# Softmax denominators of a gated cross-attention: a running tally of the probabilities on GpSimd, summed over keys once per half sequence

## The chip, the cores and the metric

One core of a Trainium2 chip runs the whole kernel as one program. The metric is device time in microseconds; the kernel before has a median of 2828.05 us over three runs (2824.18 to 2844.19). TensorE (PE in the profile) multiplies, VectorE (DVE), ScalarE (ACT) and GpSimd (POOL) work element by element, and SyncE (SP) issues nearly all DMAs from its queue. GpSimd's work in this stage reads and writes SBUF alone.

## What is computed

A cross-attention block with a geometric bias, then a mixture of experts. The change touches the attention alone, for 8 sequences of 512 rows, 16 heads of 64:

```python
g = relu(einsum('bnmd,hd->bhnm', emb, Wg) + bg)        # emb: sin and cos of box distances
a = einsum('bhqd,bhkd->bhqk', q, k) / sqrt(64)
mn = softmax(log(clip(g, 1e-06)) + a, axis=-1)          # = max(g, 1e-6) * exp(a), divided by its sum over keys
out = einsum('bhqk,bhkd->bqhd', mn, v).reshape(b, nq, H * D_V) @ Wo.T + bo
x = x + tanh(g_xattn) * out
```

The kernel works with unnormalized probabilities `prob = max(g, 1e-6) * exp(a - max)`, accumulates `prob` times V and the sum of `prob` over the keys, and divides at the end.

## The kernel before

`attend` cuts each sequence into two halves of 256 queries (`RQ`), and each half into four **units** w = 0 to 3, one for each block of 128 keys. A unit's 16 heads make four quads. `prob` is laid out keys by (heads, queries): 128 partitions, 16 x 256 columns; there are two buffers, for even and odd units. All 64 units run in one order, written out by hand for each engine in a function `step(u)`; there is no scheduler, and every engine goes through its own queue in order. In step u:

- **PE** runs four chunks c = 0 to 3. A chunk is `geometry(u, c)` (L1060, L1064, the bias g for 64 queries, all heads), `values(u-1, c)` (L1078: quad c of the last unit times V; L1083: the sums over keys, four matmuls with a block of ones that take 32 output rows each) and `scores(u+1, c)` (L1040, L1044: quad c of the next unit).
- **DVE** does after each chunk's geometry `multiply(u, c)` (L946: max with 1e-6, times exp, out of PSUM into `prob`), then `accumulate(u-1, c)` (L953/L955 add V's product out of PSUM into `acc`, L960/L962 add the sums into `acc_s`), then a third of `fractions(u+2)` (L925, L929, L933; three chunks c = 1 to 3), and at the end `clip(u+3)` (L917).
- **ACT** does the last quad's Exp of unit u, then for unit u+1 `waves` (L862, L864, L867: the sines and cosines, into `feat`), Ln for u+2 (L852) and the first three quads' Exp of u+1 (L858), with a table load ahead of each kind.
- **POOL** does `distances(u+3)` (L815, L821, L824): three kinds of tensor_tensor.
- **SP** issues z, values, keys, centres, (at w = 0) the queries and maxima of the half after, and then `relabel(u+1)` (L713): eight DMAs that move `feat` into `raw`, which `geometry(u+1)` reads. They wait for the second sine. Since a queue is in order, whatever stands before them in SP's queue holds them up.

The **tail** of half r runs inside the four units of half r+1. At w = 0 SP, behind the eight raw DMAs, issues `gather_sums` (L718: 4 DMAs, `acc_s` into `sums`, once the last add is done). At w = 1, c = 1 DVE takes `reciprocals` (L967, L969, L971: 1/sum, then its high and low parts), and SP, again behind the eight raw DMAs, `spread_reciprocals` (L728: 8 DMAs into `recs`) and `load_rows` (L732). At w = 2 PE does one `broadcast` a chunk (L1090, which waits for `recs`) and DVE a `normalize` (L976). At w = 3 PE does one `project` a chunk (L1096: 8 matmuls of 128 columns of the output matrix) and DVE `add_rows` (L983); `store_rows` (L736) ends it. For the last half the tail stands alone after the loop.

Of the kernel before, what the change touches and what calls it, by code (L numbers as in the profile page):

```python
# [549 lines left out]
def attend(nc, x, q_dram, k_dram, v_dram, negm_dram, y_dram, z_dram, c_dram, wg_feat, wo, bv, bo, gate,  # L550
# [10 lines left out]
    with ExitStack() as ctx:  # L561
# [10 lines left out]
        acc_s = [m.sb(f"acc_s{i}", [P, QUADS, RQ]) for i in range(2)]  # L572
# [35 lines left out]
        s_done, exp_done, g_done, mult_done, pv_done, acc_done, sum_done, added = (  # L608
            sem(n) for n in ("s_done", "exp_done", "g_done", "mult_done", "pv_done", "acc_done", "sum_done", "added"))
# [44 lines left out]
        def _(sp):  # L654
# [60 lines left out]
            def gather_sums(r, half):  # L715
                after(added, (r + 1) * (4 * QUADS))
                for i in range(4):
                    sp.dma_start(sums[32 * i:32 * i + 32, :], acc_s[half][32 * i:32 * i + 1, :, :]).then_inc(sum_in, 16)  # L718
# [15 lines left out]
            def store_rows(r):  # L734
                after(x1_part, (r + 1) * 4)
# [16 lines left out]
            def step(u):  # L752
# [26 lines left out]
            gather_sums(final.r, 1)  # L779
# [5 lines left out]
        def _(pool):  # L785
# [44 lines left out]

            distances(first)
# [3 lines left out]
            def step(u):  # L835
                if u.plus(3).exists():
                    distances(u.plus(3))
                if u.w == 2 and u.plus(-4).exists():
                    add_bias(u.r - 1)

            every_unit(pool, step)
            add_bias(final.r)

        @block.scalar
        def _(act):
# [45 lines left out]
        def _(dve):  # L891
# [57 lines left out]
            def accumulate(u, q):  # L949
# [44 lines left out]
            def step(u):  # L994
                before, second, third = u.plus(-1), u.plus(2), u.plus(3)
                tail = u.plus(-4).exists()
                for c in range(GC):
# [3 lines left out]
                    if u.w == 1 and c == 1 and tail:  # L1001
# [3 lines left out]
                    if u.w == 3 and tail:  # L1005
                        add_rows(u.r - 1, c)
# [6 lines left out]
            for q in range(QUADS):  # L1013
                accumulate(final, q)
            reciprocals(final.r)
            for i in range(4):
                normalize(final.r, 1, i)
            for i in range(4):
                add_rows(final.r, i)

        @block.tensor
        def _(pe):
# [46 lines left out]
            def values(u, q):  # L1069
# [11 lines left out]
                wait(pe, added, u.n * QUADS + q)  # L1081
                for i in range(4):
                    last = nc.tensor.matmul(ps_x[32 * i:32 * i + 32, 0:RQ], ones[:], prob[u.i][:, 4 * q + i, :], start=True, stop=True)  # L1083
                last.then_inc(sum_done, 1)
# [625 lines left out]
```

## Time and profile before

| | |
|---|---|
| median of three runs | 2828.05 us |
| the profiled execution: its time, its span | 2840.78 us, 2838.8 us |
| PE busy | 2359.7 us (83%) |
| DVE busy | 1588.1 us (56%) |
| ACT busy | 1312.5 us (46%) |
| POOL busy | 697.2 us (25%) |
| DMA, mean over the span | 142 GB/s |

The attention stage stands between about 575 and 1920 us of the span. Ahead of it are the projections, behind it the routing and the experts, which the diff doesn't touch. A row of the timeline is a run of like instructions: start, time from the first's start to the last's end, engine, line, operation, output <- inputs, count, and in brackets the engine's idle time just before and what ended it. The rows of one stretch, of one half sequence's w = 0 and w = 1 (1152.93 to 1187.16 us), are used throughout.

### The profile page before, as it was taken

To read this page: it belongs to the slowest core of one execution; us is meant where nothing else is said; L and a number is where in the kernel's file an instruction comes from. 1 tells how busy PE (TensorE), PEld (TensorE's weight loads), DVE (VectorE), ACT (ScalarE), POOL (GpSimd) and SP (SyncE) were. 2 spreads that over 40 slices of the span, in tenths; PEclk is the share of its full clock that TensorE was granted. 3 is DMA by queue.
4 is the path that set the end of the run, shared out by engine and by line. 5 is a ranking of instruction groups with operands and counts; after the bars stand their busy time and mean duration, and the time that the engine had idled before them with its cause. 6 is when DMAs were issued, how large, how long until landed. Compare 5 with 4: busy or idle time off the path is not lost. (4 is left out here: it accounts for less than half of the span.)

```text
span 2838.8 us, 53436 instructions
## 1 busy us (share of the span) xinstructions
PE 2359.7 (83%) x19220; PEld 1772.3 (62%) x19220; DVE 1588.1 (56%) x2619; ACT 1312.5 (46%) x1510; POOL 697.2 (25%) x713
## 2 busy tenths in 40 slices
PE   3599999769999999999999999977991199999950
PEld 2355556446666666666666666646881199999950
DVE  4577777647666566656666666632212166666633
ACT  2233333257565555555555556503330166666620
POOL 0112221122121212111111212000004444444446
PEclk8799999979999999999999999987875599999975
DMA  4333333356555555555555556516001477777744
GB/s 108 121 134 119 148 119 141 120 149 162 130 144 132 125 145 141 145 136 140 127 126 137 141 141 149 117 38 216 10 0 65 151 220 233 234 233 234 235 155 151
DMA packets 390928, 402.65 MB, mean 142 GB/s; under 512 B 76350, under 2 KB 350142, under 8 KB 390718
## 3 DMA queue, kind: packets, MB, share of 16 engines
q1 hardware_dynamic: 381402, 372.86, 46.6%
q0 software_dynamic: 9344, 27.27, 2.7%
q8 instruction: 127, 2.08, 0.3%
q14 instruction: 55, 0.44, 0.0%
HBM read 236.23 MB, written 95.90 MB: 117 GB/s over the span
## 5 line engine op out<-in xcount | busy, mean ns | idle before, releaser
L858 ACT ACTIVATE att_prob<-att_ps_s 128x1024 f32<-128x1024 f32 x256 | 259.1, 1024 | 447.4 <-PE att_ps_s L1044 445.7
L946 DVE SCALAR_TENSOR_TENSOR att_prob<-att_ps_g,att_prob 128x512 f32<-128x512 f32 x512 | 329.6, 685 | 238.3 <-PE att_ps_g L1064 237.5
L411 DVE TENSOR_REDUCE prj_top<-prj_ps_s 128x2 f32<-128x1024 f32 x256 | 297.2, 1218 | 81.1 <-PE prj_ps_s L527 81.1
L815 POOL TENSOR_TENSOR att_dist<-att_cm,centre 128x256 f32<-128x256 f32 x128 | 76.7, 618 | 1001.0 <-DVE att_turn L933 965.2
L1064 PEld LDWEIGHTS att_ps_g<-att_wide,att_raw 64*128 64x128 f32 x4096 | 279.5, 194 | 15.5
L1078 PE MATMUL att_ps_v<-att_prob,att_v 128*64 128x256 f32 x2048 | 285.4, 401 | 1.1 <-DVE att_acc L955 0.7
L1064 PE MATMUL att_ps_g<-att_wide,att_raw 64*128 64x128 f32 x4096 | 280.0, 278 | 0.0
L1044 PE MATMUL att_ps_s<-att_q,att_k 64*128 64x256 f32 x2048 | 264.7, 377 | 0.0
L1501 POOL TENSOR_TENSOR ex_w_lo<-ex_w,ex_w_hi 128x2048 fp32r<-128x2048 f32 x40 | 184.6, 4615 | 263.7 <-ACT ex_w_hi L1534 263.7
L1528 ACT ACTIVATE ex_hid<-ex_ps_h,ex_b 128x256 f32<-128x256 f32 x320 | 152.1, 476 | 153.5 <-PE ex_ps_h L1590 144.5
L1044 PEld LDWEIGHTS att_ps_s<-att_q,att_k 64*128 64x128 f32 x2048 | 195.9, 188 | 24.5
L1060 PE MATMUL att_ps_g<-att_ys,att_zs 64*128 64x512 f32 x512 | 142.4, 552 | 64.6 <-DMA att_raw<-att_feat 46.0
L1590 PE MATMUL ex_ps_h<-ex_x_hi,ex_w_hi 128*128 128x256 f32 x640 | 181.6, 284 | 8.7 <-DVE ex_w_lo L1543 5.0
L1605 PE MATMUL ex_ps_y<-ex_w_hi,ex_hid_hi 128*128 128x256 f32 x640 | 182.9, 286 | 1.6 <-issue 1.6
L1590 PE MATMUL ex_ps_h<-ex_x_hi,ex_w_lo 128*128 128x256 f32 x640 | 180.7, 282 | 0.0
L1590 PE MATMUL ex_ps_h<-ex_x_lo,ex_w_hi 128*128 128x256 f32 x640 | 180.6, 282 | 0.0
L1605 PE MATMUL ex_ps_y<-ex_w_lo,ex_hid_hi 128*128 128x256 f32 x640 | 179.7, 281 | 0.0
L1605 PE MATMUL ex_ps_y<-ex_w_hi,ex_hid_lo 128*128 128x256 f32 x640 | 179.7, 281 | 0.0
L1078 PEld LDWEIGHTS att_ps_v<-att_prob,att_v 128*64 128x64 f32 x2048 | 126.9, 139 | 73.7 <-issue 6.0
L1083 PE MATMUL att_ps_x<-att_prob,att_ones 128*32 128x256 f32 x2048 | 166.4, 397 | 0.0
L1543 DVE TENSOR_TENSOR ex_w_lo<-ex_w,ex_w_hi 128x2048 fp32r<-128x2048 f32 x40 | 91.4, 2284 | 97.4 <-ACT ex_w_hi L1518 97.4
L1040 PE MATMUL att_ps_s<-att_negm,att_pick 64*128 64x512 f32 x512 | 128.9, 500 | 17.7 <-ACT att_prob L858 16.7
(238 smaller groups left out, 4885.4 us busy)
## 6 DMA issues: line engine op xcount, KB each, us to landing
ex_w<-in_w SPq DMA_DIRECT2D x80, 1024.0 KB, 6.0
att_raw<-att_feat SPq DMA_DIRECT2D x512, 128.0 KB, 3.3
att_k<-k_rows SPq DMA_DIRECT2D x64, 512.0 KB, 5.6
att_v<-v_rows SPq DMA_DIRECT2D x64, 512.0 KB, 4.3
q_rows<-prj_q_full SPq DMA_DIRECT2D x32, 512.0 KB, 2.6
k_rows<-prj_k_full SPq DMA_DIRECT2D x32, 512.0 KB, 3.5
v_rows<-prj_v_full SPq DMA_DIRECT2D x32, 512.0 KB, 2.6
att_q<-q_rows SPq DMA_DIRECT2D x16, 1024.0 KB
```

The source lines that it names most:

```text
L411: nc.vector.tensor_reduce(top[:, t, 2 * j:2 * j + 2], ps_s[i % 2][:], op=ALU.max, axis=AX).then_inc(max_done, 1)
L858: nc.scalar.activation(out, ps_s[q % 2][:].rearrange("p e (a s) -> p e a s", a=2), ACT.Exp).then_inc(exp_done, 1)
L946: nc.vector.scalar_tensor_tensor(out=p, in0=ps_g[:, e, :].rearrange("p (h n) -> p h n", h=H), scalar=GEO_MIN, in1=p, op0=ALU.max, op1=ALU. ...
L1044: last = nc.tensor.matmul(ps_s[q % 2][:, e, a * RQ:(a + 1) * RQ], k_sb[u.i][rows[e], 2 * q + a, :], q_sb[u.half][rows[e], 2 * q + a, :], s ...
L1060: nc.tensor.matmul(ps_g[:, e, :].rearrange("p (h n) -> p h n", h=H), zs[u.i][rows[e], :], ys[blk][rows[e], :, at:at + 32], start=True, sto ...
L1064: last = nc.tensor.matmul(ps_g[:, e, :].rearrange("p (h n) -> p h n", h=H)[:, :, 8 * g:8 * g + 8], raws[u.i][rows[e], 4 * (c % 2) + g, blk ...
L1078: last = nc.tensor.matmul(ps_v[64 * e:64 * e + 64, a, :], v_sb[u.i][:, DK * h:DK * h + DK], prob[u.i][:, h, :], start=True, stop=True)
L1083: last = nc.tensor.matmul(ps_x[32 * i:32 * i + 32, 0:RQ], ones[:], prob[u.i][:, 4 * q + i, :], start=True, stop=True)
L1501: nc.gpsimd.tensor_tensor(w2_p[t.i][1][:], w2_sb[t.i][:], w2_p[t.i][0][:].bitcast(F32), ALU.subtract).then_inc(w2_low, 1)
L1528: nc.scalar.activation(hid[:, j, :], ps_h[j % 4][:, 0:SLOT_TILE], ACT.Silu, bias=b1_sb[t.i][:, j:j + 1]).then_inc(h_ready, 1)
L1590: last = nc.tensor.matmul(ps_h[j % 4][:, 0:SLOT_TILE], w1_p[t.i][a][:, k, at], x_p[c][:, k, :], start=n == 0, stop=n == 3 * KD - 1)
L1605: last = nc.tensor.matmul(ps_y[t.i][:, tb, :], hid_p[t.i][a][:, j, tb * P:(tb + 1) * P], w2_p[t.i][c][:, j, :], start=n == 0, stop=n == 3 ...
```

## The change

The 16 small matmuls of ones a unit are gone from `values`, and so is the add of their result on DVE. Instead POOL keeps `tally` (128 keys x 16 heads x 256 queries): `tally_up(u, q)` copies quad q of `prob` at w = 0 and adds it at w = 1 to 3, one step behind, with `distances` between quads 1 and 2. PE multiplies the tally with the ones once a half, in `add_up`: eight matmuls after chunk 3 of the next half's w = 0, eight after chunk 0 of w = 1; DVE copies them out in `keep_sums`. Exp of unit u now waits for the tally of unit u-2 too, since it writes the same `prob`. `acc_s` is one buffer instead of two. `gather_sums` moves from w = 0 to w = 1, `reciprocals` from c = 1 to c = 3 of w = 1. `project` makes all 256 output columns at once: the same product in 8 matmuls of 256 columns for each 128 rows (4 a chunk) instead of 16 of 128. `add_rows` goes by 256 columns, twice a half.

```diff
-        acc_s = [m.sb(f"acc_s{i}", [P, QUADS, RQ]) for i in range(2)]
+        acc_s = m.sb("acc_s", [P, QUADS, RQ])
+        tally = m.sb("tally", [P, H, RQ])
...
             def load_values(u):
-                after(sum_done, (u.n - 1) * QUADS)
+                after(pv_done, (u.n - 1) * QUADS)
...
-            def gather_sums(r, half):
-                after(added, (r + 1) * (4 * QUADS))
+            def gather_sums(r):
+                after(added, (r + 1) * 2)
...
-                if u.w == 0 and u.plus(-1).exists():
-                    gather_sums(u.r - 1, 1 - u.half)
                 if u.w == 1 and u.plus(-4).exists():
+                    gather_sums(u.r - 1)
                     spread_reciprocals(u.r - 1)
                     load_rows(u.r - 1)
...
+            def tally_up(u, q):
+                if q == 0:
+                    pool.wait_ge(mult_done, u.n * CH + CH)
+                    pool.sem_inc(relay, 1)
+                at, p = tally[:, 4 * q:4 * q + 4, :], prob[u.i][:, 4 * q:4 * q + 4, :]
+                if u.w == 0:
+                    wait(pool, sum_done, u.r * QUADS)
+                    pool.sem_inc(relay, 1)
+                    nc.gpsimd.tensor_copy(at, p).then_inc(tallied, 1)
+                else:
+                    wait(pool, tallied, (u.n - 1) * QUADS + (q + 1))
+                    nc.gpsimd.tensor_tensor(at, p, at, ALU.add).then_inc(tallied, 1)
...
-                wait(act, sum_done, (u.n - 2) * QUADS + (q + 1))
+                wait(act, pv_done, (u.n - 2) * QUADS + (q + 1))
+                wait(act, tallied, (u.n - 2) * QUADS + (q + 1))
...
-                dve.wait_ge(sum_done, u.n * QUADS + (q + 1))
-                at = acc_s[u.half][:, q, :]
-                if u.w == 0:
-                    ins = nc.vector.tensor_copy(at, ps_x[:, 0:RQ])
-                else:
-                    ins = nc.vector.tensor_tensor(at, ps_x[:, 0:RQ], at, ALU.add)
-                ins.then_inc(added, 1)
+            def keep_sums(r, i):
+                dve.wait_ge(sum_done, r * QUADS + (2 * i + 2))
+                nc.vector.tensor_copy(acc_s[:, 2 * i:2 * i + 2, :], ps_x[:].rearrange("p (q s) -> p q s", q=2)).then_inc(added, 1)
...
-                    if u.w == 1 and c == 1 and tail:
+                    if u.w == 0 and c == 3 and before.exists():
+                        keep_sums(before.r, 0)
+                    if u.w == 1 and c == 0 and tail:
+                        keep_sums(u.r - 1, 1)
+                    if u.w == 1 and c == 3 and tail:
                         reciprocals(u.r - 1)
...
-                wait(pe, added, u.n * QUADS + q)
-                for i in range(4):
-                    last = nc.tensor.matmul(ps_x[32 * i:32 * i + 32, 0:RQ], ones[:], prob[u.i][:, 4 * q + i, :], start=True, stop=True)
-                last.then_inc(sum_done, 1)
+            def add_up(r, i):
+                pe.wait_ge(tallied, (r + 1) * (4 * QUADS) - (2 - 2 * i))
+                wait(pe, added, r * 2 + i)
+                for q in (2 * i, 2 * i + 1):
+                    for h in range(4):
+                        last = nc.tensor.matmul(ps_x[32 * h:32 * h + 32, (q % 2) * RQ:(q % 2 + 1) * RQ], ones[:], tally[:, 4 * q + h, :],
+                                                start=True, stop=True)
+                    last.then_inc(sum_done, 1)
...
-                t, cols = i // 2, slice(128 * (i % 2), 128 * (i % 2) + 128)
-                for j in range(PAIRS):
-                    last = nc.tensor.matmul(ps_x[:, 0:P], acc[half][:, j, t * P:(t + 1) * P], wo_sb[:, j, cols],
+                t = i // 2
+                for j in range(4 * (i % 2), 4 * (i % 2) + 4):
+                    last = nc.tensor.matmul(ps_x[:, t * D:(t + 1) * D], acc[half][:, j, t * P:(t + 1) * P], wo_sb[:, j, :],
                                             start=j == 0, stop=j == PAIRS - 1)
```

The order on SP, in the steps w = 0 and w = 1 of a sequence's second half, in the kernel before (each name is the tile written, then the source):

```order
L671 DMA att_q<-q_rows 128x8x256
L674 DMA att_negm<-neg_max 4x2x256 x2
L713 DMA att_raw<-att_feat 128x1x256 x8
L718 DMA att_sums<-att_acc_s 32x1x32 x4
L696 DMA att_zs<-z_geometry 27x128 x2
L685 DMA att_v<-v_rows 128x1024
L680 DMA att_k<-k_rows 128x8x128
L690 DMA att_cm<-centre_rows 128x128 x2
L713 DMA att_raw<-att_feat 128x1x256 x8
L728 DMA att_recs<-att_rec_hi 1x32x32 x2
L728 DMA att_recs<-att_rec_lo 1x32x32 x2
L728 DMA att_recs<-att_rec_hi 1x32x32 x2
```

And in the changed kernel, the steps w = 0 (from the maxima on) and w = 1, and the start of w = 2:

```order
L676 DMA att_negm<-neg_max 4x2x256 x2
L715 DMA att_raw<-att_feat 128x1x256 x8
L698 DMA att_zs<-z_geometry 27x128 x2
L687 DMA att_v<-v_rows 128x1024
L682 DMA att_k<-k_rows 128x8x128
L692 DMA att_cm<-centre_rows 128x128 x2
L715 DMA att_raw<-att_feat 128x1x256 x8
L720 DMA att_sums<-att_acc_s 32x1x32 x4
L730 DMA att_recs<-att_rec_hi 1x32x32 x2
L730 DMA att_recs<-att_rec_lo 1x32x32 x2
L730 DMA att_recs<-att_rec_hi 1x32x32 x2
L730 DMA att_recs<-att_rec_lo 1x32x32 x2
```

The four DMAs of the sums have left the end of step w = 0; they now stand in w = 1 behind its raw DMAs, directly ahead of the eight that carry the reciprocals.

The order on DVE in step w = 1, around the reciprocals, before:

```order
L946 SCALAR_TENSOR_TENSOR att_prob<-att_ps_g,att_prob 128x16x32 x2
L953 COPY att_acc<-att_ps_v 128x512
L960 COPY att_acc_s<-att_ps_x 128x256
L967 RECIPROCAL att_rec<-att_sums 128x32
L969 CAST att_rec_hi<-att_rec 128x32
L971 TENSOR_TENSOR att_rec_lo<-att_rec,att_rec_hi 128x32
L925 TENSOR_SCALAR att_turn<-att_dist 128x512 x2
L946 SCALAR_TENSOR_TENSOR att_prob<-att_ps_g,att_prob 128x16x32 x2
```

And in the changed kernel, from chunk 2 of the same step on:

```order
L970 SCALAR_TENSOR_TENSOR att_prob<-att_ps_g,att_prob 128x16x32 x2
L977 COPY att_acc<-att_ps_v 128x512
L953 TENSOR_SCALAR att_turn<-att_turn 128x1024
L970 SCALAR_TENSOR_TENSOR att_prob<-att_ps_g,att_prob 128x16x32 x2
L977 COPY att_acc<-att_ps_v 128x512
L988 RECIPROCAL att_rec<-att_sums 128x32
L990 CAST att_rec_hi<-att_rec 128x32
L992 TENSOR_TENSOR att_rec_lo<-att_rec,att_rec_hi 128x32
L957 SCALAR_TENSOR_TENSOR att_turn<-att_dist,att_turn 128x512 x2
```

The three instructions of the reciprocals now stand in the last chunk, behind its multiply (L970) and just before the last part of the fractions (L957).

The order on POOL in the changed kernel, at the end of step w = 2 and in step w = 3 (before, only the L816, L822, L825 and L830 rows stood there, under their old line numbers):

```order
L822 TENSOR_TENSOR att_dist<-att_dist,inv_size 128x256 x2
L825 TENSOR_TENSOR att_dist<-att_dist 128x512
L843 TENSOR_TENSOR att_tally<-att_prob,att_tally 128x1024 x2
L830 TENSOR_TENSOR att_x<-att_x,att_bias_row 128x512
L843 TENSOR_TENSOR att_tally<-att_prob,att_tally 128x1024 x2
L816 TENSOR_TENSOR att_dist<-att_cm,centre 128x256 x2
L822 TENSOR_TENSOR att_dist<-att_dist,inv_size 128x256 x2
L825 TENSOR_TENSOR att_dist<-att_dist 128x512
L843 TENSOR_TENSOR att_tally<-att_prob,att_tally 128x1024 x2
```

Two quads of the tally now go ahead of each unit's distances and two behind them.

## Rows read from the trace of the kernel before

**Rows 1.** Busy time of each engine over 14 half sequences, from windows.
```profile
core 0: us, PE busy (x) PEld busy (x) DVE busy (x) ACT busy (x) POOL busy (x), PEclk, DMA share, GB/s
666.30:1807.90 1141.60, 1080.83 (x10810) 732.90 (x10810) 720.33 (x1383) 651.43 (x617) 208.66 (x294) 0.97 0.56 138
```
**Rows 2.** PE's timeline: the last chunk of w = 0 and the start of w = 1.
```profile
1164.84 0.59 PE L1060 MATMUL att_ps_g<-att_ys,att_zs 64*128 64x512 f32 x2
1165.27 1.05 PE L1064 MATMUL att_ps_g<-att_wide,att_raw 64*128 64x128 f32 x16
1166.25 1.08 PE L1078 MATMUL att_ps_v<-att_prob,att_v 128*64 128x256 f32 x8
1167.27 0.64 PE L1083 MATMUL att_ps_x<-att_prob,att_ones 128*32 128x256 f32 x8
1167.84 0.50 PE L1040 MATMUL att_ps_s<-att_negm,att_pick 64*128 64x512 f32 x2
1168.17 1.02 PE L1044 MATMUL att_ps_s<-att_q,att_k 64*128 64x256 f32 x8
1171.23 0.50 PE L1060 MATMUL att_ps_g<-att_ys,att_zs 64*128 64x512 f32 x2 [2.04 <-DMA att_raw<-att_feat]
```
**Rows 3.** SP's timeline over the same w = 0 and w = 1.
```profile
1153.53 0.43 SPq L736 DMA_DIRECT2D x_rows<-att_x  x1
...
1158.70 1.98 SPq L674 DMA_DIRECT2D att_negm<-neg_max  x2
1161.00 7.37 SPq L713 DMA_DIRECT2D att_raw<-att_feat  x8
1168.68 2.48 SPq L718 DMA_DIRECT2D att_sums<-att_acc_s  x4
...
1175.33 6.20 SPq L713 DMA_DIRECT2D att_raw<-att_feat  x8
1181.73 1.28 SPq L728 DMA_DIRECT2D att_recs<-att_rec_hi  x2
...
1187.11 0.39 SPq L732 DMA_DIRECT2D att_x<-in_x  x1
```
**Rows 4.** DVE's timeline: start of w = 0, and last chunk of w = 1.
```profile
1153.04 0.35 DVE L983 SCALAR_TENSOR_TENSOR att_x<-att_ps_x,att_tg,att_x 128x128 f32<-128x128 f32 x1 [2.63 <-PE att_ps_x L1096]
...
1184.69 1.29 DVE L946 SCALAR_TENSOR_TENSOR att_prob<-att_ps_g,att_prob 128x512 f32<-128x512 f32 x2 [1.19 <-PE att_ps_g L1064]
1185.89 0.68 DVE L953 COPY att_acc<-att_ps_v 128x512 f32<-128x512 f32 x1
```
**Rows 5.** Who waited for whom, 600 to 1750 us: total, times, longest.
```profile
PE att_ps_g L1060 <- DMA att_raw<-att_feat: 46.0, 14, 5.0
```
**Rows 6.** PE's timeline: starts of w = 1 and w = 2, first broadcast; one projection.
```profile
1187.16 0.59 PE L1060 MATMUL att_ps_g<-att_ys,att_zs 64*128 64x512 f32 x2
...
1191.44 0.50 PE L1090 MATMUL att_ps_x<-att_recs,att_spread 4*128 4x512 f32 x1
...
1216.44 2.05 PE L1096 MATMUL att_ps_x<-att_wo,att_acc 128*128 128x128 f32 x16
1218.42 0.51 PE L1060 MATMUL att_ps_g<-att_ys,att_zs 64*128 64x512 f32 x2
```
**Rows 7.** The last half's tail, which stands alone: DVE's timeline.
```profile
1893.24 0.35 DVE L967 RECIPROCAL att_rec<-att_sums 128x32 f32<-128x32 f32 x1 [3.65 <-DMA att_sums<-att_acc_s]
1893.62 0.18 DVE L969 CAST att_rec_hi<-att_rec 128x32 fp32r<-128x32 f32 x1
1893.84 0.19 DVE L971 TENSOR_TENSOR att_rec_lo<-att_rec,att_rec_hi 128x32 fp32r<-128x32 f32 x1
```
**Rows 8.** The same tail on PE.
```profile
1900.30 0.76 PE L1090 MATMUL att_ps_x<-att_recs,att_spread 4*128 4x512 f32 x1 [11.21 <-DMA att_recs<-att_rec_lo]
```
**Rows 9.** POOL's groups by shape: busy us, mean ns | idle before.
```profile
L829 POOL TENSOR_TENSOR att_x<-att_x,att_bias_row 128x512 f32<-128x512 f32 x16 | 20.4, 1278 | 72.1 <-DMA att_x<-in_x 72.1
L354 POOL TENSOR_TENSOR prj_ct_lo<-prj_ct,prj_ct_hi 128x1024 fp32r<-128x1024 f32 x8 | 19.1, 2392 | 134.0 <-ACT prj_ct_hi L444 134.0
L1216 POOL COPY rt_xn<-rt_xt 128x1024 f32 x8 | 8.3, 1042 | 160.4 <-DVE rt_xt L1248 160.4
```
**Rows 10.** DVE's timeline at the start of the attention stage.
```profile
578.96 0.82 DVE L917 TENSOR_SCALAR att_dist<-att_dist 128x512 f32<-128x512 f32 x1 [3.99 <-POOL att_dist L824]
581.81 1.53 DVE L925 TENSOR_SCALAR att_turn<-att_dist 128x512 f32<-128x512 f32 x2 [2.03 <-ACT att_dist L852]
...
585.32 0.42 DVE L917 TENSOR_SCALAR att_dist<-att_dist 128x512 f32<-128x512 f32 x1
```
**Rows 11.** POOL's timeline there.
```profile
578.88 1.36 POOL L815 TENSOR_TENSOR att_dist<-att_cm,centre 128x256 f32<-128x256 f32 x2
...
581.69 1.04 POOL L824 TENSOR_TENSOR att_dist<-att_dist 128x512 f32<-128x512 f32 x1
```
**Rows 12.** Windows: a wait of PE at another w = 0, and after it.
```profile
1332.00:1335.60 3.60, 0.07 (x2) 0.00 (x0) 1.00 (x3) 3.30 (x4) 2.37 (x4) 0.80 0.69 141
1335.60:1342.10 6.50, 6.45 (x46) 4.07 (x46) 2.40 (x4) 4.88 (x5) 1.04 (x1) 0.59 0.56 154
1342.00:1346.00 4.00, 4.00 (x48) 2.73 (x46) 2.46 (x5) 1.49 (x2) 0.00 (x0) 1.00 0.90 222
```

More of the change, by code:

```diff
@@ L734, in store_rows @@
             def store_rows(r):
-                after(x1_part, (r + 1) * 4)
+                after(x1_part, (r + 1) * QB)
                 sp.dma_start(x1_dram[bass.ds(r * RQ, RQ), :].rearrange("(t p) d -> p t d", p=P), x_sb[:]).then_inc(x1_stored, 16)
@@ L778, in _ @@
             load_rows(final.r)
-            gather_sums(final.r, 1)
+            gather_sums(final.r)
             spread_reciprocals(final.r)
@@ L835, in step @@
             def step(u):
+                before = u.plus(-1)
+                if before.exists():
+                    tally_up(before, 0)
+                    tally_up(before, 1)
                 if u.plus(3).exists():
                     distances(u.plus(3))
+                if before.exists():
+                    tally_up(before, 2)
+                    tally_up(before, 3)
                 if u.w == 2 and u.plus(-4).exists():
@@ L841, in _ @@
             every_unit(pool, step)
+            for q in range(QUADS):
+                tally_up(final, q)
             add_bias(final.r)
@@ L1004, in step @@
                         normalize(u.r - 1, 1 - u.half, c)
-                    if u.w == 3 and tail:
-                        add_rows(u.r - 1, c)
+                    if u.w == 3 and tail and c % 2:
+                        add_rows(u.r - 1, c // 2)
                     if second.exists() and c > 0:
@@ L1014, in _ @@
                 accumulate(final, q)
+            for i in range(2):
+                keep_sums(final.r, i)
             reciprocals(final.r)
@@ L1017, in _ @@
                 normalize(final.r, 1, i)
-            for i in range(4):
-                add_rows(final.r, i)
+            for t in range(QB):
+                add_rows(final.r, t)
         @block.tensor
@@ L1107, in step @@
                     geometry(u, c)
-                    if tail and (u.w == 2 and c > 0 or u.w == 3 and c == 0):
-                        pe.wait_ge(normed, (u.r - 1) * 4 + (c if c > 0 else 4))
-                    if tail and u.w == 3 and c > 0:
-                        pe.wait_ge(x1_part, (u.r - 1) * 4 + c)
-                    if u.w == 0 and u.plus(-5).exists():
-                        wait(pe, x1_part, (u.r - 1) * 4)
                     if before.exists():
@@ L1118, in step @@
                         scores(nxt, c)
-                    if tail and u.w in (2, 3):
-                        pe.wait_ge(added, (u.n - 1) * QUADS + (c + 1))
-                    if tail and u.w == 2:
-                        broadcast(u.r - 1, c)
-                    if tail and u.w == 3:
-                        project(u.r - 1, 1 - u.half, c)
+                    r = u.r - 1
+                    if u.w == 0 and c == 3 and before.exists():
+                        wait(pe, x1_part, r * QB)
+                        add_up(r, 0)
+                    if u.w == 1 and c == 0 and tail:
+                        add_up(r, 1)
+                    if u.w == 2 and tail:
+                        if c == 0:
+                            pe.wait_ge(added, r * 2 + 2)
+                            pe.wait_ge(acc_done, (r + 1) * (4 * QUADS))
+                        else:
+                            pe.wait_ge(normed, r * 4 + c)
+                        broadcast(r, c)
+                    if u.w == 3 and tail:
+                        if c == 0:
+                            pe.wait_ge(normed, r * 4 + 4)
+                        if c == 2:
+                            pe.wait_ge(x1_part, r * QB + 1)
+                        project(r, 1 - u.half, c)
             every_unit(pe, step)
-            pe.wait_ge(x1_part, (final.r - 1) * 4 + 4)
             for q in range(QUADS):
                 values(final, q)
-            pe.wait_ge(added, 4 * QUADS * 2 * B)
+            pe.wait_ge(x1_part, final.r * QB)
+            for i in range(2):
+                add_up(final.r, i)
+            pe.wait_ge(added, final.r * 2 + 2)
+            pe.wait_ge(acc_done, 4 * QUADS * 2 * B)
             for i in range(4):
@@ L1136, in _ @@
             for i in range(4):
-                if i > 0:
-                    pe.wait_ge(x1_part, final.r * 4 + i)
+                if i == 2:
+                    pe.wait_ge(x1_part, final.r * QB + 1)
                 project(final.r, 1, i)
```

21 lines of the change are left out of this document (10 added, 11 removed).

## The prediction, made before the changed kernel ran

> **What bounds the kernel now.** The windows come first: over 14 half sequences (1141.60 us, 81.5 us each) PE is busy 95% of the time, DVE 63%, ACT 57%, POOL 18% [rows 1]. So PE's chunks set the pace, and GpSimd has room. The timeline of PE then gives a chunk: it repeats after 4.00 us, and the sums over keys take 0.57 us of it, from 1167.27 to the next row at 1167.84 [rows 2]. The same rows show what PE is not: at the end of w = 0 it waits 2.04 us for the raw DMAs, and the list of waits has 14 such waits, 46.0 us in all, up to 5.0 us [rows 2, 5]. The timeline of SP says why. At the start of w = 0 (T0 = 1152.93) SP stores the rows after DVE's last add_rows at 1153.04, issues z, values, keys, centres, queries and maxima, and only at 1161.00 comes to the eight raw DMAs; their issue takes 7.37 us, to 1168.37, and the last lands some 2.9 us later, when PE starts w = 1 at T1 = 1171.23 [rows 2 to 4]. The step w = 0 lasts 18.3 us by SP's queue, not by PE's work of four chunks, 16 us. Steps w = 1 and, as far as the tail allows, w = 2 and w = 3 go at PE's pace.
>
> One more thing is close: the way of the sums. In w = 1 the reciprocals' eight DMAs are issued from 1181.73 to 1187.11 behind the raw ones, and the first broadcast runs at 1191.44, without a wait [rows 3, 6]. How long that way is when it stands alone is seen in the last half's tail: 3.65 us for the gather, then from the end of rec_lo (1894.03) to the broadcast (1900.30) 6.3 us [rows 7, 8].
>
> **What is removed.** Per half, PE loses 16 x 0.57 us of sums and gains 4 x 0.57 in `add_up`: per step -2.28 us, and +1.14 each in w = 0 and w = 1. DVE loses 16 adds and gets two copies; it is not the bound, so nothing. `project` makes 16 matmuls of 256 columns instead of 32 of 128: 1.98 us a chunk now (1216.44 to 1218.42) [rows 6]. The nearest row for 256 columns is the scores' four in two row groups, 0.95 us, or 0.475 for each pair (1168.17 to about 1169.1) [rows 2]; four in a row at that price are 1.9 us. I take 1.9, -0.3 us a half; from both sides, nothing saved, or a quarter of the step (2 us a half).
>
> **Step w = 0: nothing.** What sets its end is SP's queue from the last add_rows on, and none of its instructions ahead of the raw DMAs changes. PE's own work there falls to 4 x 3.43 + 1.14 = 14.9 us, and the difference is waited. `gather_sums` stood behind the raw DMAs, so its leaving frees nothing that PE waits for. DVE's last fractions can come up to 2 us later without harm: the sines end about 6 us after T0 and the queue is not there before 8.1 (1161.00) [rows 3].
>
> **Step w = 1: -1.1 us** (-2.28 + 1.14). The raw DMAs for w = 2 were issued by T1 + 10.3 (1181.53) [rows 3], ahead of need.
>
> **Step w = 2: the new wait.** Times after T1. The raw DMAs end at 10.3; only then the gather is issued, and with 3.65 us it is in at about 14.1 [rows 3, 7]. DVE comes to the reciprocals in chunk 3: geometry 3 ends at 3.43 + 1.14 + 6.86 + 1.33 = 12.8, multiply takes 1.3, accumulate 0.6 [rows 4], so 14.7. Reciprocal, cast and difference take 0.8 [rows 7], end 15.5, and 6.3 us later, at 21.8, the broadcast can go. PE is ready for it after w = 1 (14.8) and a chunk of w = 2 (3.6, with the gap beside other matmuls), at 18.5. That is a wait of 3.3 us with DVE undisturbed; before there was none.
>
> DVE is not undisturbed. The end of `multiply` in chunk 3 is what `tally_up` waits for. POOL then issues two adds back to back. The nearest row is a difference of two tensors over 128x1024, 2392 ns; 128x512 with two inputs takes 1278, about the same rate. A copy takes 1042 [rows 9]. And a DVE instruction that meets one of POOL's waits: L917, 0.42 us alone at 585.32, takes 0.82 at 578.96 while POOL runs L815, and L925's pair 1.53 us while L824 runs from 581.69 to 582.73; POOL's pair is itself lengthened to 1.36 us, so the two take turns [rows 10, 11]. The cast (rec_hi) comes about 1 us after the multiply and finds the first add in progress until 2.5: +1.5 us. rec_lo comes just behind it and finds the second add: +2.4 us. No row shows an instruction like rec_lo in that place: at the one end it doesn't wait, at the other it waits the whole add. I take the wait, by the nearest rows (10). The broadcast is then at T1 + 25.7, and PE has waited 7.2 us.
>
> After a wait of 3.6 us PE works slowly: in the window behind one the granted clock is 0.59 and the first chunk takes 6.4 us, against 4.00 at a clock of 1.00, that is 2.4 us more, as at the lower of its two levels (1.2 against 2.4 GHz) for some 5 us; after 2.04 us of waiting it did not fall: the four chunks from 1171.23 to 1187.16 took 4 us each [rows 2, 6, 12]. So w = 2: -2.3 + 7.2 + 2.4 = **+7.3 us**. What SP does later does not add: spread, load_rows and w = 2's loads are out by about T1 + 28.5, its raw DMAs in by about 38, and w = 3 starts at 25.7 + 0.4 + 3 x 4.06 + 2.4 = 40.7.
>
> **Step w = 3: -2.6 us** (-2.3 and -0.3 of the projection). POOL's adds (9.6 us) and distances (3.5) fit in every step; the copies at w = 0 of a half, done in step w = 1, wait for `add_up` and end about T1 + 13, ahead of the Exp that writes those quads. If that cover were gone, Exp would be late and scores behind it.
>
> **The sum.** A half: 0 - 1.1 + 7.3 - 2.6 = +3.6 us, in 15 halves 54. The first half has no tail, but the adds hold its fractions up there, about +4. At the very end POOL's four adds (9.6 us) after the last multiply run beside the values and sums that took as long: 0. Together +58 on the profiled 2840.8, which lies 12.7 above the median; on the median, 2828 + 58 = **2886 us**.
>
> **Rivals.** (1) *DVE is held up everywhere.* The fractions' last part (L933) reads two SBUF tensors and meets the tally's adds after chunk 3 of w = 2 and w = 3. Each of its two can wait an add; in w = 3 the next multiply is then late and PE waits 1.0 us more, and a wait at w = 0 and the first half a little more: +4.8 a half, 2828 + 72 + 6 = 2906. For it: rows 10 and 11; against: they are for instructions with one input. The Trainium skill, page "SBUF — State Buffer", section "Who interferes with whom", says that a VectorE instruction with two SBUF inputs contends with a GpSimd instruction that reads SBUF, one fully blocking; by that rule this rival holds, and no row here shows it. (2) *DVE is held up less.* Only the cast waits: the stall is 4.8, a half +1.2, 2850. Neither waits: 3.3, a half -0.3, about 2826; if the clock then stays up too, -2.7, 2790. (3) *PE's work is all that counts.* If the raw DMAs come earlier (fewer waits in SP's queue) and the reciprocals in time, each half saves 4 x 2.28 - 2.28 + 0.3 = 7.1 us, 2828 - 107 = 2721. It decides if rec_lo ends before about T1 + 12. Against it: the gather can't be in before 14. (4) *GpSimd becomes the bound*: 9.6 + 3.5 + 1.3 = 14.4 us in w = 2 against steps of 14.8 and more; it would need adds of 2.8 us or more.
>
> **Chances.** The forecast 0.42, rival 1 0.20, GpSimd slower than the rows (2900 and up) 0.02; the two milder cases of rival 2 around 2826 to 2850 0.22; with the clock up 0.05; rival 3 0.09. Below 1% (28 us) this kernel can hardly be told from no change: slower by over 1% 0.64, within 1% 0.22, faster 0.14. The range of 8 in 10 goes from 2800 to 2920; the forecast's own is 2865 to 2905.
>
> **What would show it.** The sums' DMAs right behind the raw ones in w = 1; rec_hi or rec_lo longer than 0.2 us; the broadcast of w = 2 waiting 5 to 8 us for recs, and 0.6 of clock after it; w = 0 unchanged at 18 to 20 us; w = 3 shorter by 2.6. The forecast is wrong if the reciprocals are spread in time, if w = 0 gets shorter, or if an add of 128x1024 on GpSimd takes far from 2.4 us.

## The result, and the profile after

The changed kernel takes 2902.32 us (median of three runs, 2891.64 to 2903.87) against 2828.05. The ratio on record is 1.022, 95% interval 1.020 to 1.025; it equals the quotient to 2838.82 us, the median of 25 runs of the kernel before beside the first experiments, while the two medians of three would give 1.026. The change makes the kernel slower, by some 2.2%; whether by more than 2% the interval just leaves open. The time is inside the forecast's range and 16 us above its number. The profiled span is 2890.0 us, 51.2 more than before: less than the 74 us between the medians, since the profiled execution before lay 12.7 us above its median and the one after 10.7 us below. What follows explains these 51 us.

The first rows of the page of the changed kernel. Beside the table of the kernel before, PE's busy time has fallen from 2360 to 2288 us and POOL's has gone from 697 to 1225, and yet the span is longer:

```profile
span 2890.0 us, 49667 instructions
...
PE 2287.7 (79%) x17172; PEld 1738.1 (60%) x17172; DVE 1672.4 (58%) x2363; ACT 1314.5 (45%) x1510; POOL 1225.0 (42%) x969
```

The list of who waited for whom, 600 to 1900 us (total, times, longest). Before, the raw DMAs were by far PE's longest wait [rows 5]; DVE's `prob` and `acc_s` made it wait 6 us each. Now the reciprocals (`recs`) lead, and DVE and ACT have come in:

```profile
PE att_ps_x L1122 <- DMA att_recs<-att_rec_lo: 105.9, 15, 9.1
...
PEld att_ps_g L1086 <- DVE att_prob L970: 50.4, 40, 6.0
...
PE att_ps_g L1086 <- DVE att_prob L970: 34.7, 41, 5.6
PEld att_ps_s L1066 <- ACT att_prob L882: 25.4, 23, 1.9
...
PE att_ps_g L1086 <- DMA att_raw<-att_feat: 19.9, 13, 3.5
```

Where the time went by step. Each length is the mean, over 14 half sequences, of the distance between the starts of the first geometry of one step and of the next in PE's timeline (before: 666.30 to 1807.89 us; after: 674.39 to 1850.66):

| us | w = 0 | w = 1 | w = 2 | w = 3 | half | first half |
|---|---|---|---|---|---|---|
| before | 19.6 | 17.5 | 18.6 | 25.9 | 81.5 | 67.8 |
| after | 20.0 | 15.4 | 25.4 | 23.3 | 84.0 | 73.8 |
| difference | +0.5 | -2.2 | +6.8 | -2.6 | +2.5 | +6.0 |
| forecast | 0 | -1.1 | +7.3 | -2.6 | +3.6 | +4 |

Of the 51.2 us, 14 halves make 35, the first half 6, and 8.4 stand in the last half and all that comes behind it, the rest (2) ahead of the first unit.

Now one way of the sums, to be read against [rows 3, 4]. SP's timeline in one w = 1, which starts at T1 = 1367.53: the raw DMAs, then the gather, then, after 4.5 us in which SP waits for DVE, the reciprocals.

```profile
1373.66 5.82 SPq L715 DMA_DIRECT2D att_raw<-att_feat  x8
1379.59 2.71 SPq L720 DMA_DIRECT2D att_sums<-att_acc_s  x4
1386.83 1.19 SPq L730 DMA_DIRECT2D att_recs<-att_rec_hi  x2
```

DVE's timeline there. The multiply of chunk 3 (L970) ends at 1381.76; the reciprocal waits 1.15 us for the gather; the cast takes 0.52, and rec_lo, 0.19 us before [rows 7], takes 2.29:

```profile
1380.47 1.29 DVE L970 SCALAR_TENSOR_TENSOR att_prob<-att_ps_g,att_prob 128x512 f32<-128x512 f32 x2 [0.62 <-PE att_ps_g L1090]
1381.68 0.68 DVE L977 COPY att_acc<-att_ps_v 128x512 f32<-128x512 f32 x1
1383.51 0.35 DVE L988 RECIPROCAL att_rec<-att_sums 128x32 f32<-128x32 f32 x1 [1.15 <-DMA att_sums<-att_acc_s]
1383.89 0.52 DVE L990 CAST att_rec_hi<-att_rec 128x32 fp32r<-128x32 f32 x1
1384.45 2.29 DVE L992 TENSOR_TENSOR att_rec_lo<-att_rec,att_rec_hi 128x32 fp32r<-128x32 f32 x1
```

And POOL's: two adds from 1382.02 to 1386.69, which is where rec_lo's 2.29 us end (1386.74):

```profile
1382.02 4.67 POOL L843 TENSOR_TENSOR att_tally<-att_prob,att_tally 128x1024 f32<-128x1024 f32 x2 [1.26 <-DVE att_prob L970]
```

PE, in the same place, starts the broadcast at T1 + 25.5 (forecast 25.7) after 6.88 us of waiting, and works at half speed behind it, the 16 geometry matmuls in 1.91 us against 1.05:

```profile
1393.04 0.79 PE L1122 MATMUL att_ps_x<-att_recs,att_spread 4*128 4x512 f32 x1 [6.88 <-DMA att_recs<-att_rec_lo]
1393.76 0.80 PE L1086 MATMUL att_ps_g<-att_ys,att_zs 64*128 64x512 f32 x2
1394.35 1.91 PE L1090 MATMUL att_ps_g<-att_wide,att_raw 64*128 64x128 f32 x16
```

The windows show the clock, 1.00 ahead of the wait and 0.50 behind it, as in [rows 12]:

```profile
1382.00:1386.00 4.00, 4.00 (x44) 2.89 (x40) 2.78 (x4) 1.02 (x1) 3.98 (x2) 1.00 0.03 6
1386.00:1392.60 6.60, 0.16 (x2) 0.00 (x0) 4.07 (x7) 4.58 (x5) 4.91 (x7) 0.87 0.04 5
1392.00:1397.00 5.00, 3.96 (x23) 2.93 (x25) 1.38 (x3) 4.66 (x5) 5.00 (x3) 0.50 0.63 157
```

(The windows overlap by 0.6 us.)

### The profile page after: what moved, and what is told of

Read it like the earlier page. It is cut to its first block and busy times, and to the rows that moved or that the text cites. A ratio compares the mean times of both kernels' runs of the same rounds, so it can differ in the third digit from the quotient of the medians.

```text
span 2890.0 us, 49667 instructions
## 1 busy us (share of the span) xinstructions
PE 2287.7 (79%) x17172; PEld 1738.1 (60%) x17172; DVE 1672.4 (58%) x2363; ACT 1314.5 (45%) x1510; POOL 1225.0 (42%) x969
## 5 line engine op out<-in xcount | busy, mean ns | idle before, releaser
L843 POOL TENSOR_TENSOR att_tally<-att_prob,att_tally 128x1024 f32<-128x1024 f32 x192 | 455.9, 2395 | 285.6 <-DVE att_prob L970 285.6
L970 DVE SCALAR_TENSOR_TENSOR att_prob<-att_ps_g,att_prob 128x512 f32<-128x512 f32 x512 | 328.9, 683 | 177.1 <-PE att_ps_g L1090 176.3
L1090 PEld LDWEIGHTS att_ps_g<-att_wide,att_raw 64*128 64x128 f32 x4096 | 289.4, 200 | 25.9 <-issue 11.2
L1090 PE MATMUL att_ps_g<-att_wide,att_raw 64*128 64x128 f32 x4096 | 291.1, 284 | 10.3 <-issue 10.3
L1104 PE MATMUL att_ps_v<-att_prob,att_v 128*64 128x256 f32 x2048 | 295.6, 412 | 2.4 <-DVE att_acc L979 2.4
L886 ACT ACTIVATE att_turn<-att_turn 128x1024 f32<-128x1024 f32 x64 | 67.7, 1057 | 222.3 <-DVE att_turn L957 222.3
L840 POOL COPY att_tally<-att_prob 128x1024 f32<-128x1024 f32 x64 | 71.7, 1150 | 214.5 <-PE att_ps_x L1114 206.5
```

The lines of the kernel that those rows point to most:

```text
L843: nc.gpsimd.tensor_tensor(at, p, at, ALU.add).then_inc(tallied, 1)
L970: nc.vector.scalar_tensor_tensor(out=p, in0=ps_g[:, e, :].rearrange("p (h n) -> p h n", h=H), scalar=GEO_MIN, in1=p, op0=ALU.max, op1=ALU. ...
L1090: last = nc.tensor.matmul(ps_g[:, e, :].rearrange("p (h n) -> p h n", h=H)[:, :, 8 * g:8 * g + 8], raws[u.i][rows[e], 4 * (c % 2) + g, blk ...
L1104: last = nc.tensor.matmul(ps_v[64 * e:64 * e + 64, a, :], v_sb[u.i][:, DK * h:DK * h + DK], prob[u.i][:, h, :], start=True, stop=True)
```

## The experiments

The theory: PE's loss in w = 2 has two causes, the later order of the sums' way (the gather behind the raw DMAs, the reciprocals in chunk 3) and the DVE instructions that wait out GpSimd's adds. Rivals: either alone, or GpSimd's work as such. The table at the end of this section has every kernel's steps, measured like those above. The kernel before, run beside them, took 2839 to 2843 us, so gains are read best from the ratios.

**Sums taken sooner.** On the changed kernel:

```diff
-                if u.w == 1 and u.plus(-4).exists():
+                if u.w == 0 and u.plus(-1).exists():
                     gather_sums(u.r - 1)
+                if u.w == 1 and u.plus(-4).exists():
                     spread_reciprocals(u.r - 1)
...
                     if u.w == 0 and c == 3 and before.exists():
                         keep_sums(before.r, 0)
-                    if u.w == 1 and c == 0 and tail:
-                        keep_sums(u.r - 1, 1)
-                    if u.w == 1 and c == 3 and tail:
+                        keep_sums(before.r, 1)
+                    if u.w == 1 and c == 1 and tail:
                         reciprocals(u.r - 1)
...
                         add_up(r, 0)
-                    if u.w == 1 and c == 0 and tail:
-                        add_up(r, 1)
+                        add_up(r, 1)
```

> The changed kernel with the sums taken sooner: both groups of add_up behind chunk 3 of w = 0, both copies of the sums on DVE there, the gather issued at the end of SP's step w = 0 and the reciprocals in chunk 1 of w = 1, as in the kernel before. The tally on GpSimd stays as it is. Theory (the sums' way through SP's queue and DVE makes PE wait in w = 2, 6.9 us and then the low clock): w = 2 falls from 25.4 us to 16 to 18, w = 1 by 1.1, w = 0 stays at about 20; some 9 us a half, 2902 to about 2767 us, below the kernel before. Rival (GpSimd's tally itself holds the other engines up, wherever the sums stand): under 30 us of gain, 2870 or more.

Measured: 2853.27 us, ratio to the kernel before 1.005 (1.003 to 1.007). The gain is 49 us, between the two sides (135, and under 30). The wait for recs is gone from w = 2 (6.9 to 0.3 us a half), yet w = 2 falls only to 20.8. In its place PE waits 2.0 us a half there for DVE's multiply, and the granted clock averages 0.89 over these steps. DVE's timeline at the start of a w = 2 in this kernel, two instructions of the fractions that take 1.28 us undisturbed:

```profile
1693.71 5.40 DVE L958 SCALAR_TENSOR_TENSOR att_turn<-att_dist,att_turn 128x512 f32<-128x512 f32 x2
1699.03 0.41 DVE L942 TENSOR_SCALAR att_dist<-att_dist 128x512 f32<-128x512 f32 x1
1699.37 1.27 DVE L971 SCALAR_TENSOR_TENSOR att_prob<-att_ps_g,att_prob 128x512 f32<-128x512 f32 x2
```

POOL's and PE's there. The two adds run over the same 5 us as the fractions; the multiply comes behind the fractions in DVE's queue, and geometry waits for it.

```profile
1693.45 5.11 POOL L844 TENSOR_TENSOR att_tally<-att_prob,att_tally 128x1024 f32<-128x1024 f32 x2 [6.94 <-DVE att_prob L971]
```
```profile
1700.70 0.50 PE L1086 MATMUL att_ps_g<-att_ys,att_zs 64*128 64x512 f32 x2 [1.66 <-DVE att_prob L971]
```

In the changed kernel, where w = 2 has the long wait for recs, it has none for the multiply: the one had hidden the other. The expectation had the first cause right and left the second out of the other steps.

**Distances first in w = 2.** In POOL's step w = 2 alone, `distances(u.plus(3))` goes ahead of the first two quads of the tally:

```diff
-                if before.exists():
+                late = u.w == 2
+                if before.exists() and not late:
                     tally_up(before, 0)
                     tally_up(before, 1)
                 if u.plus(3).exists():
                     distances(u.plus(3))
+                if before.exists() and late:
+                    tally_up(before, 0)
+                    tally_up(before, 1)
```

> The changed kernel, only in GpSimd's step w = 2 the distances go ahead of all four quads of the tally, so that GpSimd is idle while DVE makes the reciprocals. Theory (cast and rec_lo wait for GpSimd's adds): the cast (median 1.4 us) and rec_lo (2.3 us) take 0.2 us each again, PE's wait for recs in w = 2 falls from about 7 to 3.5 us, 15 halves x 3.4 = 51 us less, 2850 us; if the clock then stays up too, another 2.4 us a half, 2815. Rival (the two instructions are long for another reason, or their length is hidden behind the DMAs' queue): they stay long, or the wait for recs stays at 6 us or more, 2890 to 2902.

Measured: 2863.1 us, 1.008 (1.006 to 1.011). This kernel's two instructions, by line (min/median/max ns), which in the changed kernel stand at 181/1428/2345 and 191/2285/2289:

```profile
L994 DVE CAST att_rec_hi<-att_rec x16: 181/182/1849, 709.2 to 1914.5; 128x32 fp32r<-128x32 f32 x16
```
```profile
L996 DVE TENSOR_TENSOR att_rec_lo<-att_rec,att_rec_hi x16: 191/192/2271, 709.4 to 1914.7; 128x32 fp32r<-128x32 f32 x16
```

The wait for recs falls from 6.9 to 4.1 us a half, w = 2 to 23.0. So the two instructions were long because they met POOL's adds; the edit as a whole is worth 39 us.

**The order alone.** The kernel before with the gather in w = 1 and the reciprocals in chunk 3, no tally. Two places move at once, SP's and DVE's:

```diff
-                if u.w == 0 and u.plus(-1).exists():
-                    gather_sums(u.r - 1, 1 - u.half)
                 if u.w == 1 and u.plus(-4).exists():
+                    gather_sums(u.r - 1, 1 - u.half)
...
-                    if u.w == 1 and c == 1 and tail:
+                    if u.w == 1 and c == 3 and tail:
```

> The kernel before with the change's order of the sums' way alone: the gather behind the raw DMAs of w = 1 instead of w = 0, the reciprocals in chunk 3 instead of 1. No tally. Theory (the order alone, with DVE undisturbed, makes PE wait in w = 2): reciprocals end at T1 + 16.4, recs in at 22.7, PE ready at 20.2, a wait of 2.5 us in 15 halves: 2828 + 37 = 2865 us, without a fall of the clock. Rival (the order costs nothing without GpSimd's adds beside it): 2828, no wait for recs.

Measured: 2911.97 us, 1.024 (1.019 to 1.029). The wait is about what was expected (2.35 to 3.6 us, 2.7 on average), but w = 2 grows by 5.1 us, not 2.5: the granted clock, 1.00 over these steps before, averages 0.89, which makes the other 2.4. PE's timeline at one of the shortest waits, and the windows around it:

```profile
1313.07 0.59 PE L1089 MATMUL att_ps_x<-att_recs,att_spread 4*128 4x512 f32 x1 [2.41 <-DMA att_recs<-att_rec_lo]
1313.60 0.79 PE L1059 MATMUL att_ps_g<-att_ys,att_zs 64*128 64x512 f32 x2
1314.19 1.91 PE L1063 MATMUL att_ps_g<-att_wide,att_raw 64*128 64x128 f32 x16
```
```profile
1311.00:1314.00 3.00, 0.93 (x3) 0.89 0.24 50
1314.00:1317.00 3.00, 3.00 (x24) 0.54 0.79 207
1317.00:1320.00 3.00, 3.00 (x29) 1.00 1.00 245
```

(Columns of the windows: length, PE busy, granted clock, DMA share, GB/s.) The new order of the sums' way costs, without the tally and without the matmuls' removal, as much as the whole change did. Which of its two places does it, the trace tells in part. SP's gather and DVE's reciprocal in that same w = 1:

```profile
1297.81 3.44 SPq L718 DMA_DIRECT2D att_sums<-att_acc_s  x4
1305.97 0.34 DVE L966 RECIPROCAL att_rec<-att_sums 128x32 f32<-128x32 f32 x1
```

The last of the four DMAs landed at 1302.43, and DVE did not wait: it came to the reciprocal only 3.5 us later, behind chunk 3. So it was in 12 of the 15 halves with a tail inside (2.1 to 6.5 us later). An estimate from these rows: a reciprocal made at 1302.43 would, with 0.8 us for the three instructions and 6.3 to the broadcast [rows 7, 8], have let the broadcast go at 1309.5, and PE was ready at 1310.66. By this estimate it was the reciprocals' place in chunk 3, not the gather's behind eight DMAs, that made PE wait here; neither was run alone. In the changed kernel the gather lands later, and DVE waits for it in 10 of the 15 halves, 11.3 us in all.

**Queries behind the raw DMAs, on the first experiment.** In SP's step, `relabel(nxt)` goes ahead of `load_queries(u.plus(4))`:

```diff
-                if u.w == 0 and u.plus(4).exists():
-                    load_queries(u.plus(4))
                 if nxt.exists():
                     relabel(nxt)
+                if u.w == 0 and u.plus(4).exists():
+                    load_queries(u.plus(4))
```

> The first experiment's kernel (sums taken sooner) and the queries and maxima of the next half issued behind the eight raw DMAs of w = 0 instead of ahead. Theory (the step w = 0 lasts as long as SP's queue from the last add_rows to the raw DMAs): w = 0 falls from about 20 us by up to 2.9 us, 15 halves, 2767 to about 2730 us; less if the sines come late since DVE's fractions wait for GpSimd. Rival (w = 0 is set by something else, such as the transfers' time or GpSimd): no change against the first experiment.

Measured: 2853.9 us, 1.005 (1.003 to 1.007): the rival. With GpSimd's long adds and the sums taken sooner, w = 0 is no longer set by SP's queue.

**The same edit on the kernel before.**

> The kernel before with one edit in SP's queue: the queries and maxima of the next half go behind the eight raw DMAs of w = 0 instead of ahead. Theory (in the kernel before w = 0 lasts as long as SP's queue): the raw DMAs start 2 to 3 us sooner, w = 0 falls from 19.6 us to about 16.7, PE's wait is under 2 us and the clock stays up in w = 1 (17.5 to 16.2): some 4 us a half, 2839 to about 2780 us. Rival (the transfers' time or the sines set it): within 10 us of the kernel before.

Measured: 2779.62 us, 0.979 (0.977 to 0.981), w = 0 at 16.5 and w = 1 at 16.0. So in the kernel before it was SP's queue, as the prediction read it.

**Adds cut short**, first with the sums taken sooner, then on the changed kernel. Both kernels leave out the sums of key blocks 1 to 3, so their results are not those of the attention; they serve for the time alone:

```diff
-                    nc.gpsimd.tensor_tensor(at, p, at, ALU.add).then_inc(tallied, 1)
+                    nc.gpsimd.tensor_tensor(at[:, :, 0:8], p[:, :, 0:8], at[:, :, 0:8], ALU.add).then_inc(tallied, 1)
```

> The first experiment's kernel (sums taken sooner) with GpSimd's adds cut to 8 of their 256 columns, so that the sums of key blocks 1 to 3 are left out of the tally; the copies at w = 0 stay whole. Theory (what the sooner sums didn't bring, w = 2 at 20.8 us and w = 0 at 21.0, is DVE held up by GpSimd's adds, which makes multiply and the sines late): w = 0 falls to 18.3, set by SP's queue, w = 1 to 14.5, w = 2 to 16.3, w = 3 stays at 23: 9 us a half less, 2853 to about 2715 us. Rival (these steps are set by PE's own work, the ACT chain or the DMA queue whatever GpSimd does): less than 40 us gained.

Measured: 2757.67 us, 0.972 (0.970 to 0.974); w = 2 falls to 16.8, the first half from 73.9 to 65.0. The adds cost 96 us there. w = 0 falls only from 21.0 to 19.8, not to 18.3, so 2715 was too low.

> The changed kernel as it is, with GpSimd's adds cut to 8 of their 256 columns (the sums of key blocks 1 to 3 are left out). Theory (the changed kernel's loss has two parts, the place of the gather, which alone makes PE wait 3 to 3.5 us for recs, and the adds, which make it 7): w = 2 at 14.5 + 3.3 + 2 to 4, about 20 us instead of 25.4, first half as quick as PE; 2902 to about 2790 us. Rival (the adds cost nothing but in the reciprocals): 2850.

Measured: 2830.8 us, 0.997 (0.995 to 0.999): w = 2 takes 21.6 us and the wait for recs is 3.5 us, against the forecast's 3.3 for an undisturbed DVE. 72 us of the changed kernel are the adds', more than expected from the rival, less than the theory's 112: w = 0 did not fall, as its wait for the raw DMAs rose from 1.4 to 2.75 us.

**Adds in four pieces**, with the sums taken sooner:

```diff
-                    nc.gpsimd.tensor_tensor(at, p, at, ALU.add).then_inc(tallied, 1)
+                    for h in range(4):
+                        last = nc.gpsimd.tensor_tensor(at[:, h], p[:, h], at[:, h], ALU.add)
+                    last.then_inc(tallied, 1)
```

> The first experiment's kernel with each add of 128x1024 made in four of 128x256, some 0.62 us each, 10 us a unit instead of 9.5: the same work on GpSimd, only in shorter instructions. Theory (a DVE instruction waits to the end of the GpSimd instruction it meets, not for the work behind it): the fractions (L957, L949) wait 0.6 us at most instead of up to 2.3, w = 0 and w = 2 fall by some 2 to 3 us each, 2853 to about 2790. Rival (the two engines share the port's time, so that DVE loses in proportion to GpSimd's work): no gain, 2845 to 2860.

Measured: 2772.18 us, 0.976 (0.973 to 0.978), faster than the kernel before. The same sums are made, POOL is busy for longer, and 81 us are gone. The two kernels' groups of adds (one big, then in pieces), busy us and mean ns:

```profile
L844 POOL TENSOR_TENSOR att_tally<-att_prob,att_tally 128x1024 f32<-128x1024 f32 x192 | 463.5, 2436 | 317.2 <-DVE att_prob L971 317.2
```
```profile
L845 POOL TENSOR_TENSOR att_tally<-att_prob,att_tally 128x256 f32<-128x256 f32 x768 | 612.3, 831 | 173.0 <-DVE att_prob L973 173.0
```

POOL gives 149 us more to the adds, and the fractions' instruction of 0.68 us (L958, here L960) now takes at most 1.52 us instead of 2.85, and 1.13 on average instead of 1.87. That is against the rival that DVE loses in proportion to GpSimd's work.

**Adds in pieces on the changed kernel, with its late sums.**

> The changed kernel with its late gather, only GpSimd's adds in four pieces of 128x256. Theory (the place of the gather costs 3.3 us of waiting and the clock's fall in w = 2, the length of the adds the rest): cast and rec_lo take under 0.9 us each, PE waits 4 to 4.5 us for recs instead of 6.9, w = 2 at 22 to 23 us; w = 0 hardly less; 2902 to about 2850 us. Rival (the place of the gather doesn't matter once the adds are short): 2790 or less.

Measured: 2841.84 us, 1.000 (0.998 to 1.001); rec_lo's median is 634 ns, the wait for recs 4.4 us, w = 2 22.8.

**All three, and with distances first.** Sums sooner, adds and copies in pieces, queries behind; then with the distances ahead of all quads in every step.

> All three cures together: sums taken sooner, GpSimd's adds and copies in pieces of 128x256, and the queries' DMAs behind the raw ones. Theory (with DVE hardly held up, w = 0, at 20.3 us in the sixth experiment, is again set by SP's queue, as it was in the kernel before): w = 0 falls to 16.5 to 17.5, the clock stays up in w = 1 (16.8 to 15): 4 to 5 us a half, 2772 to about 2710 us. Rival (w = 0 is now set by the sines and DVE, as the fourth experiment showed with long adds): within 12 us of 2772.

Measured: 2765.41 us, 0.974 (0.972 to 0.976). Against the kernel with the adds in pieces that is 7 us, within the two intervals, for the queries' place and the copies in pieces together, as the rival had it: w = 0 is still 19.5, though PE no longer waits for the raw DMAs there.

> As the ninth, and in every GpSimd step the distances go ahead of all four quads of the tally, so that GpSimd is idle when DVE makes the last part of the fractions behind multiply. Theory (what is left of DVE's waits stands there, 0.6 us for each of two instructions): up to 1.5 us a unit less where the sines are late, 2660 to 2700 us. Rival (the later tally makes Exp wait for tallied, or meets the next TENSOR_SCALARs instead): no gain or a loss.

Measured: 2776.68 us, 0.978 (0.976 to 0.980): no gain. In w = 0 PE now waits 0.5 us a half for the tally. (The profiled execution, whose steps stand below, is the fastest of the four, 2763.90 us.)

The lengths in us, read as above, and PE's waits for recs in w = 2, a half:

| kernel | w = 0 | w = 1 | w = 2 | w = 3 | half | recs |
|---|---|---|---|---|---|---|
| before | 19.6 | 17.5 | 18.6 | 25.9 | 81.5 | 0 |
| after | 20.0 | 15.4 | 25.4 | 23.3 | 84.0 | 6.9 |
| sums sooner | 21.0 | 16.7 | 20.8 | 23.4 | 81.9 | 0.3 |
| distances first in w = 2 | 20.1 | 15.6 | 23.0 | 23.4 | 82.1 | 4.1 |
| before, order alone | 19.1 | 17.4 | 23.7 | 25.8 | 86.0 | 2.7 |
| before, queries behind | 16.5 | 16.0 | 18.6 | 25.9 | 77.0 | 0.0 |
| sooner, adds cut | 19.8 | 16.3 | 16.8 | 22.7 | 75.4 | 0.3 |
| after, adds cut | 20.0 | 16.4 | 21.6 | 22.6 | 80.7 | 3.5 |
| sooner, pieces | 20.3 | 16.8 | 16.9 | 22.6 | 76.5 | 0.4 |
| after, pieces | 19.9 | 15.7 | 22.8 | 22.7 | 81.1 | 4.4 |
| sooner, pieces, queries | 19.5 | 17.0 | 16.9 | 22.6 | 76.1 | 0.3 |
| the same, distances first | 19.3 | 17.0 | 16.9 | 22.7 | 75.9 | 0.4 |

## Why the prediction was right, and where it was off

The time lies 16 us from the forecast's number and 4 us from that of rival 1 (2906), so the number alone can't choose between them. The steps can: the new wait was right in kind and size, rival 1 came true in part beside it, and w = 1 more than made up for that: a half cost 2.5 us, not 3.6. In the profiled executions the change is +51 us against the forecast's +58, and by the medians of three +74, so how near the number came depends on the executions compared.

- **The new wait in w = 2.** Forecast 7.2 us of waiting and +7.3 for the step; measured 6.9 and +6.8. Its parts hold too: 3.3 us for the order of the sums' way with DVE undisturbed (3.5 with the adds cut), the rest from cast and rec_lo (POOL kept idle there brought the wait down to 4.1). The prediction took the gather as in ahead of the reciprocal; it came after in 10 of the 15 halves. In the place shown the cast then met less of the first add.
- **rec_lo waits.** The rows of before showed such a meeting only for instructions with one input; the median of 2.29 us shows it for rec_lo. The Trainium skill's page "SBUF — State Buffer", section "Who interferes with whom", says that a DVE instruction with two SBUF inputs contends with a GpSimd instruction that reads SBUF, and that one of them blocks fully. The trace agrees: rec_lo has two such inputs, and so have the fractions' last two instructions, 5.40 us for 1.28 with the sums taken sooner.
- **Rival 1, DVE held up everywhere,** came true in kind and in part of its size: the wait for the multiply in w = 3 is 0.6 us a half (it had 1.0), in w = 0 0.9, and the first half lost 6 us, not 4. The sum left it out.
- **w = 1 was mis-sized.** The step "-1.1 us (-2.28 + 1.14)" measured -2.2. At a granted clock of 1.00 it held: w = 1 took 15.9 us before (4 of 14 halves) and mostly 14.8 after. But before, the clock averaged 0.905 over the steps of w = 1, and their mean was 17.5; after, it averaged 0.974, at 1.00 in 11 of 14. The prediction had read one half, whose 2.04 us of waiting left the clock up, as if all were so; the 14 waits of 46.0 us [rows 5] make 3.3 us each. That these waits took the clock down before is shown: with the queries behind they are gone (0.1 us a half), the clock is 1.00 over all 14 steps of w = 1, and they take 16.0. That it stays up after the change since the wait for raw has fallen to 1.4 us beside shorter ones for DVE and ACT is argued; with the adds cut the wait for raw is 2.75 again, the clock 0.90 and w = 1 16.4 us, which fits.
- **w = 3: the right size by luck.** -2.6 was forecast and measured. But with the adds cut the step takes 22.6 us, 3.2 less than before: what left PE saved more than forecast, since PE's waits for `acc_s` (0.25 us a half) went too and its idle time before geometry fell by 0.4, and rival 1's wait of 0.6 took the surplus away.
- **w = 0: "nothing", right in size, only in part for the reason given.** SP's queue set it before (the edit of the queries alone brings 60 us there). In the changed kernel the waits are for raw 1.4, for Exp 0.9 and for multiply 0.9 us a half. The sentence that DVE's fractions can come up to 2 us late without harm fell: with the adds the multiply is late by those 0.9 us, and with the adds cut that wait is gone. The wait for Exp is then still 0.8, so it has another cause, which stays open. The step is 20.0 us with the adds and without them: that the two limits lie so near each other is chance.
- **The projection.** A chunk took 1.92 us (1346.79 to 1348.71) against the 1.9 taken.
- **The end.** The last half and what comes behind it cost 8.4 us more than before, where the sum had 3.6. "At the very end: 0" was not what missed: from the end of the last multiply to the first broadcast of the tail it takes 22.7 us (1927.82 to 1950.55) against 22.0 (1878.32 to 1900.30). The last half's w = 2 took 28.2 us against 18.6, with a wait for recs of 9.1. Its w = 0, where no queries stand in SP's queue, took 18.2 against 15.9, and 16.4 with the adds cut.

Not tried: what sets w = 0 at 19.5 us once the adds are in pieces. Its waits there are for DVE's copy of the first sums (0.8), ACT (0.6) and multiply (0.6); that they come from the two groups of `add_up` in a row is argued, not shown.

## What to carry to other kernels

Taking work off the busiest engine pays only if what it fed stays in time. Here four small DMAs a half moved behind eight others, and three short DVE instructions moved back by two chunks, cost 2.4% by themselves: in w = 2 some 2.7 us of waiting and about as much again (2.4) through the clock that fell with the wait. Before moving a small step later, add up its whole way, DVE's place as well as the DMA queue's, to the instruction that needs it. When GpSimd gets work beside DVE, give it short instructions and place them away from what DVE does on the critical way; in this kernel DVE paid for the length of one GpSimd instruction rather than for GpSimd's total. And look whether a bound step waits on a queue's order before anything else: one swap of two DMA groups in the kernel before was worth 2.1%, most of what the best version with a tally brings (2.6%).

## What the runs showed of the hardware

- A DVE instruction of 32 columns that takes 0.19 us (rec_lo) took 2.29 us, the median of 16, behind GpSimd adds of 2.36 us; a pair of 1.28 us took 5.40 beside two adds. Instructions with one input were held up as well: the cast of 0.18 us took 1.43 in the median and up to 2.35. Instructions with one input from PSUM and one from SBUF (multiply, L970) kept their 0.68 us (671 to 693 ns in all 512) beside the same adds.
- Four adds of 128x256 take 3.3 us (4 x 831 ns; the shortest took 712 each) where one of 128x1024 takes 2.4; the kernel gained 81 us by it.
- The prediction took 2.04 us of PE's waiting as harmless and 3.6 us as costly. With the order alone, a wait of 2.41 us was followed by a granted clock of 0.54 over the next 3 us, and waits of 2.7 us on average lengthened the step by 5.1 us.
